# Perceiver-style block: the head's loads and splits cut into halves, x loaded behind them

**Trace summary.** One profiled execution on the slowest core, in us unless ns is written; L12 is line 12 of the kernel. 1 busy time (PEld: TensorE's weight loads), 2 busy tenths in 40 slices (PEclk: granted clock), 3 DMA queues, 4 the chain that ended last, 5 costly groups with the idle time before them and its releaser, 6 DMA issues.

```text
span 202.3 us, 4578 instructions
## 1 busy us (share of the span) xinstructions
PE 188.8 (93%) x1800; PEld 146.7 (73%) x1800; DVE 134.2 (66%) x285; ACT 110.8 (55%) x230; POOL 70.8 (35%) x89
## 2 busy tenths in 40 slices
PE   7799999979999999999999999899999997799993
PEld 6567878635667677989897896356777765699992
DVE  2566476679888984365345736798889443587774
ACT  3665756789677774044265267888888413022210
POOL 1239997799996102121010107950202210100000
PEclk9999999999999999999999999999999999999999
DMA  5999000000000000590000000899002900000000
GB/s 179 389 410 400 17 0 3 2 0 3 3 0 0 3 3 0 187 416 23 0 3 2 2 0 0 313 416 341 29 3 52 385 10 0 0 0 5 0 0 26
DMA packets 5044, 18.33 MB, mean 91 GB/s; under 512 B 920, under 2 KB 1824, under 8 KB 4256
## 3 DMA queue, kind: packets, MB, share of 16 engines
q1 hardware_dynamic: 5024, 18.05, 23.5%
HBM read 17.91 MB, written 0.13 MB: 89 GB/s over the span
## 4 chain that ended last, share of the span: by engine, by line
PE 73%; DVE 10%; issue 7%; ACT 6%; DMA 2%; SPq 0%; POOLq 0%; POOL 0%; DVEq 0%; ACTq 0%
PE bank L484 11%; PE wide L726 7%; PE bank L628 7%; PE bank L666 6%; PE wide L607 6%; PE bank L502 5%; PE bank L519 5%; DVE nmx L1202 5%; PE wide L580 4%; PE bank L726 4%; PE bank L673 4%; ACT prob L973 3%; DMA ctx_raw<-in_ctxT 2%; PE wide L817 2%; PE bank L916 2%
## 5 line engine op out<-in xcount | busy, mean ns | idle before, releaser
L1202 DVE TENSOR_REDUCE nmx<-wide 128x1 f32<-128x1024 f32 x32 | 38.7, 1222 | 8.1 <-PE wide L607 4.7
L973 ACT ACTIVATE prob<-wide,nmx 128x1024 f32<-128x1024 f32 x32 | 35.7, 1114 | 9.1 <-DVE nmx L1202 8.7
L628 PEld LDWEIGHTS bank<-consts,prob 64*128 64x128 f32 x480 | 18.5, 138 | 14.9 <-issue 12.0
L628 PE MATMUL bank<-consts,prob 64*128 64x64 f32 x480 | 20.8, 225 | 2.7 <-DVE pt L1229 1.0
L1229 DVE COPY pt<-bank 128x512 f32<-128x512 f32 x30 | 20.5, 683 | 2.8 <-PE bank L628 2.6
L983 ACT ACTIVATE pt<-bank 128x512 f32<-128x512 f32 x30 | 17.9, 597 | 5.9 <-PE bank L628 5.7
L357 POOL TENSOR_TENSOR sm<-sm,half 128x1 f32<-128x1 f32 x8 | 4.4, 552 | 44.9 <-DVE sm L1149 39.4
L365 POOL TENSOR_TENSOR krs<-kss,half 128x4 f32<-128x4 f32 x16 | 17.0, 1071 | 7.1 <-DVE kss L1185 7.1
L666 PE MATMUL bank<-pt,vals 128*64 128x256 f32 x128 | 15.7, 383 | 0.0
L484 PE MATMUL bank<-wkv_hi,ctx_hi 128*128 128x512 f32 x32 | 11.2, 430 | 1.3 <-ACT ctx_hi L1040 1.3
L944 ACT ACTIVATE kT<-bank,cols 128x512 f32<-128x512 f32 x8 | 5.5, 687 | 12.5 <-PE bank L502 12.5
(11 more groups left out here) (244 smaller groups left out, 436.2 us busy)
## 6 DMA issues: line engine op xcount, KB each, us to landing
wgu<-in_wgu SPq DMA_DIRECT2D x8, 512.0 KB, 6.3
wdn<-in_wdn SPq DMA_DIRECT2D x1, 2176.0 KB, 8.8
w<-in_w SPq DMA_DIRECT2D x2, 1024.0 KB, 8.8
ctx_raw<-in_ctxT SPq DMA_DIRECT2D x3, 512.0 KB, 7.7
wq<-in_wq SPq DMA_DIRECT2D x1, 1024.0 KB, 6.9
wo<-in_wo SPq DMA_DIRECT2D x1, 1024.0 KB, 11.7
watt<-in_watt SPq DMA_DIRECT2D x1, 1024.0 KB, 4.8
wkv_raw<-in_wkv SPq DMA_DIRECT2D x1, 640.0 KB, 8.8
```

Source lines behind the costliest of these rows:

```text
L628: mm = pe.transpose(turned_bank(l, i, x)[:, kt * T:(kt + 1) * T], prob[at, i % 3, kt * P:(kt + 1) * P], ident[at, at])
L973: act.activation(prob[:, i % 3], scores(l, i)[:], ACT.Exp, bias=nmx[:, l, i:i + 1], accum_out=sums[:, l, i:i + 1]).then_inc(sem(f"exp{l}"), 1)
L1202: dve.tensor_reduce(nmx[:, l, i:i + 1], scores(l, i)[:], AX.X, ALU.max, negate=True).then_inc(sem(f"nmx{l}"), 1)
```

**Starting point.**

| what | value |
|---|---|
| median of 3 runs | 204.62 us (204.45 to 205.33) |
| profiled execution | 204.11 us, span 202.3 us |
| busy share of the span | PE 93%, PEld 73%, DVE 66%, ACT 55%, POOL 35% |
| granted TensorE clock, mean | 1.0 |
| chain that ended last | PE 73%, DVE 10%, issue 7%, ACT 6%, DMA 2% |
| DMA in the first 16 us | 5.29 MB, mean 331 GB/s |

**Computes.**

```python
def _L0_xattn_ref(inputs, latent, wq, wk, wv, wo, q_norm_w, k_norm_w):
    H, HK, D = 16, 4, 64; G = H // HK
    q = (latent @ wq.T).reshape(B, S_q, H, D)
    k = (inputs @ wk.T).reshape(B, S_kv, HK, D)
    v = (inputs @ wv.T).reshape(B, S_kv, HK, D)
    q = rmsnorm(q, q_norm_w); k = rmsnorm(k, k_norm_w)
    ...
    attn = softmax(einsum('bkgqd,bksd->bkgqs', q, k))
    return einsum('bkgqs,bksd->bkgqd', attn, v) ... @ wo.T

# x (2, 64, 256), ctx_1024 (2, 1024, 256)
x = x + _L0_xattn_ref(ctx_1024, _layernorm(x), ...)
x = x + _L0_attn_ref(_layernorm(x), ...)      # a scan and a feed-forward
x = x + _L0_ffn_ref(_layernorm(x), ...)       # 8 experts, top 2
x = x + _L1_xattn_ref(_layernorm(x), ctx_1024, ctx_1024, ...)
x = x + _L1_attn_ref(_layernorm(x), ...)
x = x + _L1_ffn_ref(_layernorm(x), ...)       # 16 experts, top 2
```

**Change tried.** The first weights come in two loads, one for each half of the contraction, with a half of the first context chunk behind each; x comes after them. ScalarE rounds each half as it lands, VectorE forms the low part of each half right behind that (the second half of the context's low part was GpSimd's before), and the layer norm of x follows. TensorE awaits the weights half by half, runs four warm-up products in place of six, and turns the normed x ahead of tile 3 in place of within tile 0.

```diff
--- before.py
+++ after.py
@@ -305,11 +305,11 @@
             def load(name, dst, src):
                 sp.dma_start(dst, src).then_inc(sem("dma_" + name), 16)
 
+            for k in range(KT):
+                half_c = slice(k * CHUNK // 2, (k + 1) * CHUNK // 2)
+                load(f"wkv0_{k}", wkv_raw[0][:, k], t["wkv0"][:, k])
+                load(f"ctx0_{k}", ctx_raw[:, 0, :, half_c], t["ctxT"][0][:, :, half_c])
             load("x", xs[:], t["x"])
-            load("wkv0", wkv_raw[0][:], t["wkv0"])
-            for hf in range(2):
-                half_c = slice(hf * CHUNK // 2, (hf + 1) * CHUNK // 2)
-                load(f"ctx0_{hf}", ctx_raw[:, 0, :, half_c], t["ctxT"][0][:, :, half_c])
             load("consts", consts[:], t["consts"])
             load("ctx1", ctx_raw[:, 1], t["ctxT"][1])
             load("wq0", wq0[:], t["wq0"])
@@ -368,13 +368,12 @@
             def ctx_lo_part(c, hf):
 
                 n = CHUNK // 2
-                pool.wait_ge(sem("ctx_hi"), 2 if c == 0 else c + 2)
+                pool.wait_ge(sem("ctx_hi"), c + 2)
                 sl = slice(c * CHUNK + hf * n, c * CHUNK + (hf + 1) * n)
                 pool.tensor_tensor(ctx_lo[:, :, sl], ctx_raw[:, c, :, hf * n:(hf + 1) * n],
                                    ctx_hi[:, :, sl].bitcast(F32), ALU.subtract).then_inc(sem("ctx_lo_pool"), 1)
 
             rsqrt("lnA")
-            ctx_lo_part(0, 1)
             for i in range(NCTX):
                 key_rsqrt(i)
                 if i == 4:
@@ -464,8 +463,6 @@
                 c = i // 4
                 if not low and (i == 2 or i % 4 == 0):
                     pe.wait_ge(sem("ctx_hi"), {0: 1, 2: 2}.get(i, c + 2))
-                if i == 0 and not low:
-                    pe.wait_ge(sem("wkv_split0"), 1)
                 if i >= 4:
                     pe.wait_ge(sem("kn0"), i - 3)
                     pe.wait_ge(sem("v0"), i - 3)
@@ -474,13 +471,13 @@
                 for n, (a, w) in enumerate(parts):
                     if low is not None and low != (n == 2):
                         continue
-                    if n == 1 and i == 0:
-                        pe.wait_ge(sem("wkv_split0"), 2)
-                    if n == 2 and i % 4 == 0 and c < 3:
-                        pe.wait_ge(sem("ctx_lo_dve"), c + 1)
-                    if n == 2 and i in (2, 12, 14):
-                        pe.wait_ge(sem("ctx_lo_pool"), {2: 1, 12: 2, 14: 3}[i])
+                    if n == 2 and (i == 2 or i % 4 == 0) and c < 3:
+                        pe.wait_ge(sem("ctx_lo_dve"), {0: 1, 2: 2}.get(i, c + 2))
+                    if n == 2 and i in (12, 14):
+                        pe.wait_ge(sem("ctx_lo_pool"), {12: 1, 14: 2}[i])
                     for k in range(KT):
+                        if i == 0 and n < 2:
+                            pe.wait_ge(sem(("wkv_hi0", "wkv_lo0")[n]), k + 1)
                         mm = pe.matmul(kv_bank(i)[:], a[:, k, sl], w[:, k, :],
                                        start=(n == 0 and k == 0), stop=(n == 2 and k == KT - 1))
                 if low is not False:
@@ -727,11 +724,10 @@
                 return mm
 
             pe.wait_ge(sem("blank"), 1)
-            keep_warm(6, decays_flat)
-            kv_mm(0, False)
-            turn("lnA", zn, bank_a)
-            kv_mm(0, True)
-            for i in range(1, 4):
+            keep_warm(4, decays_flat)
+            for i in range(4):
+                if i == 3:
+                    turn("lnA", zn, bank_a)
                 kv_mm(i)
 
             pe.wait_ge(sem("kept"), nth(KEPT, "lnA"))
@@ -1032,10 +1028,10 @@
                 if l == 0:
                     out_high(3)
 
-            loaded(act, "wkv0")
-            act.activation(wkv_hi[0][:], wkv_raw[0][:], ACT.Copy).then_inc(sem("wkv_split0"), 1)
             for hf in range(2):
                 half_c = slice(hf * CHUNK // 2, (hf + 1) * CHUNK // 2)
+                loaded(act, f"wkv0_{hf}")
+                act.activation(wkv_hi[0][:, hf], wkv_raw[0][:, hf], ACT.Copy).then_inc(sem("wkv_hi0"), 1)
                 loaded(act, f"ctx0_{hf}")
                 act.activation(ctx_hi[:, :, half_c], ctx_raw[:, 0, :, half_c],
                                ACT.Copy).then_inc(sem("ctx_hi"), 1)
@@ -1297,18 +1293,20 @@
 
             def ctx_lo_chunk(c):
 
-                n = CHUNK // 2 if c == 0 else CHUNK
-                dve.wait_ge(sem("ctx_hi"), 1 if c == 0 else c + 2)
-                sl = slice(c * CHUNK, c * CHUNK + n)
-                low(ctx_lo[:, :, sl], ctx_raw[:, c, :, 0:n], ctx_hi[:, :, sl], "ctx_lo_dve")
+                dve.wait_ge(sem("ctx_hi"), c + 2)
+                sl = slice(c * CHUNK, (c + 1) * CHUNK)
+                low(ctx_lo[:, :, sl], ctx_raw[:, c], ctx_hi[:, :, sl], "ctx_lo_dve")
 
 
             dve.memset(decays[:].rearrange("p k b t -> p (k b t)"), 0.0).then_inc(sem("blank"), 1)
+            for k in range(KT):
+                half_c = slice(k * CHUNK // 2, (k + 1) * CHUNK // 2)
+                dve.wait_ge(sem("wkv_hi0"), k + 1)
+                low(wkv_lo[0][:, k], wkv_raw[0][:, k], wkv_hi[0][:, k], "wkv_lo0")
+                dve.wait_ge(sem("ctx_hi"), k + 1)
+                low(ctx_lo[:, :, half_c], ctx_raw[:, 0, :, half_c], ctx_hi[:, :, half_c], "ctx_lo_dve")
             loaded(dve, "x")
             layer_norm("lnA", xs[:])
-            dve.wait_ge(sem("wkv_split0"), 1)
-            low(wkv_lo[0][:], wkv_raw[0][:], wkv_hi[0][:], "wkv_split0")
-            ctx_lo_chunk(0)
             keep_turned("lnA", bank_a)
             ctx_lo_chunk(1)
             for i in range(NCTX + 6):
```

**After the run.** Slower: a run takes 0.6% more time than it did.

The changed kernel takes 206.24 us (205.43 to 207.13), the kernel before 205.09 us (204.09 to 206.04) beside it: a ratio of 1.006, 95% interval 1.0032 to 1.0088. It is slower by 1.15 us, and 206.24 us lies outside the range forecast.

The account below looks back on a forecast made before the run. The prediction took the third context chunk and GpSimd's roots behind it to bound the kernel: 1.2 us gained at the head, about 1.0 us given back as waits, 0.2 us kept, from 204.62 to 204.4 us, range 203.6 to 205.0.

Parts of the forecast that it names:

- no change: Whole kernel: time within 0.5% of before, chance 0.83; faster by over 0.5% had 0.12, slower 0.05.
- 0.2 us of gain: Whole kernel: what stays of 1.2 us gained at the head after about 1.0 us returns as waits by 29 us.
- the end of the first tile of keys: Head, TensorE: tile 0 ends at about 7.0 us, as less must land before the first product.
- the gain at 1.2 us: Head, TensorE: the stream up to the query projection moves about 1.2 us forward, an estimate.
- the third chunk of the context: Head, ScalarE's wait until 12.29 us: landing moves 0.2 us at most, since the same bytes stand ahead.
- one more DMA issue: Head, loads: one extra issue fits into the 1.2 us moved forward, together with a later layer norm.
- GpSimd's chain of roots: Up to 29 us: almost gapless after the third chunk, so TensorE arrives earlier and waits, giving back about 1.0 us.
- the clock and a late x: TensorE: late x holding back the turn, or its clock falling in new waits, makes the kernel slower; chance 0.05.
- about 9.3 us: Head, layer norm of x: the normed x comes later, at about 9.3 us, and this fits.

**Why the prediction was wrong.**

The forecast was 204.4 us (203.6 to 205.0), no change; measured were 206.24 us against 205.09 us, a ratio of 1.006 (1.0032 to 1.0088).

Even an unchanged kernel would have missed that range by a little: the kernel before, at 204.62 us in the three runs that the forecast started from, took 205.09 us beside the changed one. The rest of the miss, 1.15 us of loss where 0.2 us of gain was forecast, is the change's.

**The main cause is the halved loads.** Cutting the first weights into two loads slows the transfers at the head: 244 GB/s from 2 to 8 us where the kernel before has 327. In every trace with halved weights the stretch has 266 GB/s or less, in every one with whole weights 310 or more, whatever else was changed. The price shows where nothing else differs: with the change's order of work (the layer norm behind the splits, the turn of the normed x behind tile 2), six warm-up products and x loaded first, the kernel takes 1.0009 of the time before (0.9986 to 1.0032) with whole weights and 1.0068 (1.0042 to 1.0095) with the same weights as two loads. With x behind, as in the change, the halving alone isn't resolved (1.0046 with halves, 1.0038 with whole weights), and the intervals are wide. But from whole weights with x first to halves with x behind the medians rise by 0.84 us, and from whole weights with x behind to halves with x first by 0.80 us. A cost of x behind would be added in the one and taken off in the other, so the halving takes 0.7 us (by the ratios) to 0.8 us (by the medians) of the 1.15 us and the place of x less than 0.1 us, if the two add up. The other 0.3 to 0.4 us are open.

How it goes, step by step as the prediction took them:

1. *The prediction put the end of the first tile of keys, tile 0, at about 7.0 us and the gain at 1.2 us.* This step failed first. The first half of the weights did land early (ScalarE rounds it at 3.55 us, the whole weights at 4.57 us before), but tile 0 needs both halves, and the second came at 6.34 us. Tile 0's last product then starts beside 8.1 us, as in the kernel before (7.97 us for the pair, 8.08 us after), and tile 1 at 8.55 us against 8.52 us. Nothing was gained at the head.

2. *It let the third chunk of the context move by 0.2 us at most, since the same bytes stand ahead of it, and let one more DMA issue fit in without a cost.* Bytes were the wrong measure. In the traces ScalarE waits for the third chunk until 13.64 us where it was 12.29 us. The extra load takes 0.4 to 0.6 us on the issuing queue (the second chunk is issued at 4.18 us where it was 3.59 us) while the DMA engines' used share falls from 0.98 to 0.88. But not all of those 1.35 us is the change's. A kernel with the very loads of before (new order, six warm-ups) has the chunk at 13.52 us in its trace, and one with whole weights and x behind at 13.56 us, in executions of 205.46 and 205.36 us; so the chunk comes up to 1.2 us apart with the same loads, and the 12.29 us, from an execution of 204.11 us, was an early one. A single trace gave a landing time that I used as fixed. That the slower transfers cost their time through this chunk is therefore likely but not shown: by the traces alone the halved kernels have it only 0.1 to 0.6 us later than those two.

   The Trainium skill ("DMA: Bandwidth & Descriptors", Bandwidth) says to gather transfers into 1 MiB or more, since small ones fall well short of peak; its figures are for loads that GpSimd issues. By that rule the halves should be the slower; the trace agrees in direction for loads of the SP queue, 244 against 327 GB/s.

3. *It had GpSimd's chain of roots (the power -0.5 of each tile's sums of squares) decide when TensorE goes on, and gave the new order of work no cost in that chain.* The first part held: from the third root to TensorE's turn of the fourth pair of scaled keys 11.82 us pass in both kernels (15.35 to 27.17 us, 16.75 to 28.57 us), and from that turn to the end 175.1 and 175.0 us. The second part failed, and this is a rival to the late chunk. The change puts the turn of the normed x behind tile 2, with VectorE's copy of it and the second chunk's low part behind that; the normed x itself is written from 10.15 us on where about 9.3 us was forecast, and the first root starts at 13.74 us where it was 11.23 us. When VectorE then takes up the third chunk (14.73 us), it has waited for it only 0.74 us, where it waited 1.89 us before. So of the 1.40 us by which the third root is late in this trace, a punctual chunk could give back about 0.7 us; the other 0.7 us are the new order's. This is an estimate from the rows of one execution. The runs allow it and don't show it: the new order with the old loads and six warm-ups took 0.2 us more than the kernel before, with an interval that ends at 0.65 us.

4. *It counted the clock and a late x as the ways to lose, with a chance of 0.05 for slower.* I gave the clock too little. The second half of the weights leaves TensorE waiting in the middle of tile 0. In the changed kernel with six warm-ups it waited 1.59 us there in the traced execution, and the granted clock was 0.65 from 8 to 12 us, mostly the lower of the two levels (1.2 of 2.4 GHz); the pair's turn came at 30.51 us. With the loads of before and four warm-ups, after 1.95 us of waiting, two products took 1.05 us instead of 0.62, and the kernel 207.2 us; with six it took 205.30 us. That is 1.7 us by the ratios to the kernels before (1.9 us by the medians) for two warm-up products. In the change itself putting the two back gave 206.14 against 206.24 us, no difference that the runs resolve. Single executions do lose by the clock: with only VectorE's low part and copy exchanged, the changed kernel's trace shows 1.05 us for two products from 8.16 to 9.9 us. Four of the changed kernel's seven executions had a mean granted clock of 0.992 and took 206.24 to 207.13 us, the other three 205.43 to 206.24 us; of the kernel before, in the comparison with six warm-ups, all but one of 23 had 0.997 or more.

   The granted clock of the kernel with four warm-ups and the old loads reads 1.00 from 8 to 12 us, though only 11 products fit where 20 do at full pace. The Trainium skill ("TensorE: Matmul & The Clock Gate", Seeing it yourself) warns that the recorded clock events can be unreliable; the products' durations decide here.

Open: whether a halved load is slow by its 2 KB rows or by its extra issue, which weren't parted (back to back the share used was 0.83, so idle engines are at least part of it); through which landing the slower transfers cost their time; how often the clock falls in the changed kernel, as single traces show one execution each; and how the 0.3 to 0.4 us that the halving leaves are shared by the new order and the clock.

**What to carry to other kernels.**

Before cutting a load in two to start earlier, ask what needs the second half: if the first consumer needs both, only the second landing counts, and it came 1.8 us later here than the whole did (6.34 against 4.57 us). Where the head is bound by transfers, count the transfers' rate and the issues, not the bytes ahead of a chunk, and follow the chunk whose landing starts the tightest chain behind it, together with the work that your new order puts ahead of it on the same engine (VectorE's wait for it shrank from 1.89 to 0.74 us here). A landing read from one trace is one draw; hold its execution's time against the median before building a sum on it.

**What was not expected of the hardware.**

- One load of 512 KB as two of 256 KB lowered the rate of the stretch from 2 to 8 us, which was 310 to 327 GB/s, to 234 to 266 GB/s, and the DMA engines' used share, which was 0.93 to 0.98, to 0.78 to 0.88, though several loads were queued.
- A gap of 1.95 us behind four warm-up products left TensorE at half pace until 13 us; behind six, with a gap of 1.05 us, it went on at full pace. Six are no guarantee: with halved weights and a gap of 1.59 us the pace was half from about 9 to 12.6 us. Behind four, gaps of 0.83 and 0.97 us came with half pace until 10.6 us in one trace, gaps of 0.38 and 1.10 us with full pace in another.
- With two waits written ahead of its first activation, one for each half of the weights, ScalarE's table load ran only when the second half was there: 1.28 us at 7.68 us instead of at 0.73 us. With a single wait ahead it ran at 0.73 us.
